# Kernel chain worked batch by batch, h turned ahead of the convolutions, three Y chunks in idle Gram banks

## The chip, the core and the metric

The kernel runs on one core of a Trainium2 chip. The metric is the device time of one execution in microseconds (us), the median of several runs; lower is better. One execution is also recorded by the hardware profiler; its views name the engines PE (TensorE), PEld (TensorE's weight loads), DVE (VectorE), ACT (ScalarE), POOL (GpSimd) and SP (SyncE).

## What is computed

32 batches of 256 rows by 512 columns go through two residual blocks over one adjacency matrix. Cut to what matters:

```
h   = relu(layernorm(x))
z_l = h W_lang^T;  z_g = h W_grav^T;  v = h W_V^T
A_l = relu(cosine(z_l, z_l)) without its diagonal
A_g = exp(-|z_g - z_g'|^2 / (2 sigma^2)) without its diagonal
K   = w * rownorm(A_l * adj) + (1 - w) * rownorm(A_g * adj)
x1  = x + (K v) W_O^T
out = x1 + (adj * adj) applied to relu(layernorm(x1)) + bias
```

## The kernel before

The weights are folded once at the start: A = W^T W for the cosine ("l") and the distance ("g") kernel, and W_V W_O in one. All large products are made from a high and a low part of each operand, so one product becomes two or three.

The batches are worked in 16 pairs. The first pair (0) and the last (15) have code of their own, pairs 1 to 14 run in a loop of two pairs a turn. Each engine has its own program; the order of its work is written out by hand, and semaphores carry what one engine needs of another (`after(engine, name, per, p, n)` waits until step n of pair p is counted under that name). TensorE, VectorE, ScalarE and GpSimd all work strictly in the order written, so a waiting instruction holds up all behind it.

For pair p the order on TensorE (lines 391 to 425) is: the **Y stage**, four chunks of Y for l and four for g (`project_y`, lines 308 and 310), with the turning of the last pair's mixed kernel (`turn_k`, line 365) ahead of the last g chunk; `attend`, the product of the last pair's kernel with V; the **Gram products** of both batches (line 327), from which the cosines and distances come; then the **V stage**: `mirror` of batch 0, V chunk 0, `mirror` of batch 1, V chunk 1, `spread_squares`, V chunk 2, `spread_norms`, V chunk 3. At the end come the four turns of the next pair's h (`turn_h_chunk`) among the four convolutions of the last pair (`convolve`).

A chunk that TensorE writes into PSUM is read by ScalarE (its high part, `split_hi`, line 487) and then by VectorE (the rest, `split_lo` and `split_y`, line 650; for h `twice_rest`, line 667); only then is its bank free. There are eight banks of 512 columns. Four are Gram banks (two for each batch), one is `rows`, and three form a ring that is used in the fixed order `PLACES`: 21 places a pair, each taking the bank of the place three before it (`bank`). Three of the four turned chunks of h go to Gram banks that are idle by then (`H_TURNED`).

`rows` holds row vectors, spread over all partitions by transposes of broadcast columns (`spread`, line 343): first the squared norms of both batches, which ScalarE copies to SBUF (`copy_sq_rows`, line 530), then, in the same bank, the inverse norms of both, which VectorE reads in `sum_cosine` (line 711).

The chain that leads to the mixed kernel runs beside the V stage. VectorE takes diagonals of the Gram matrices (line 697) and masks the cosines (line 702); GpSimd makes the inverse norms (`inverse_norms`, lines 988 and 991) and behind them adds the bias to the last pair's four chunks (`add_bias`, line 983). VectorE forms distances (line 729), ScalarE clamps them (line 536) and takes their exponential (line 540). In the next pair's Y stage VectorE sums the exponentials row by row (`sum_gauss`, reductions in line 738, then three column instructions in lines 742, 744 and 746), ScalarE scales (line 546) and VectorE mixes (line 753). There GpSimd also moves x (`move_x`, line 999) as each store to memory ends. The finished outputs (`finish`, line 784) free the ring banks of the convolutions.

Of the kernel before, what the change touches and what calls it, by code (L numbers as in the profile page):

```python
# [10 lines left out]
P = 128  # L11
# [7 lines left out]
def adjacency_block(nc, x, adj, w_lang_t, w_grav_t, w_v, w_o_t, gate_logit, log_sigma, bias, out):  # L19
# [11 lines left out]
    with ExitStack() as ctx:  # L31
# [6 lines left out]
        def sem(name):  # L38
# [5 lines left out]
        rows = ctx.enter_context(nc.psum_tensor("rows", [P, GP, N], F32))  # L44
# [10 lines left out]
        PLACES += [place for place in TURNS_AND_OUTPUTS if place[0] != "hT_lo" or place[1] not in H_TURNED]  # L55
# [39 lines left out]
        def col(name, n=C, dt=F32):  # L95
# [25 lines left out]
            mm_q q_copied mm_s dg_l dg_g nrm_c rn_ready mm_bcl kl_mask kl_sum  # L121
            mm_bcg sqb y_lin y_dist kg_exp kg_sum
# [26 lines left out]
        def ring_bank(name, j):  # L149
            if name == "hT_lo" and j in H_TURNED:  # L150
                return flat(H_TURNED[j][0])
            return ring[place_of(name, j) % 3][:]
# [86 lines left out]
        def _(pe):  # L239
# [56 lines left out]
            def project_y(p, kind, js=range(DC)):  # L296
                for j in js:
                    name = f"y{KIND[kind]}_lo"
                    dst = bank(name, j, p)
# [40 lines left out]
            def spread(column, done):  # L340
                for c in range(C):
                    b, k = divmod(c, NC)
                    mm = pe.transpose(rows[:, b, k * P:(k + 1) * P], column[:, c:c + 1].to_broadcast([P, P]), ident[:])  # L343
                mm.then_inc(S[done], 1)

            def spread_squares(p, first=False):
                if first:
                    pe.wait_ge(S["c_inexact"], 2)
                after(pe, "kl_sum", C, p - 1, C)
                after(pe, "dg_g", C, p, C)  # L350
                spread(sq, "mm_bcg")

            def spread_norms(p):
                after(pe, "sqb", 1, p, 1)
                after(pe, "rn_ready", 1, p, 1)
                spread(rn, "mm_bcl")
# [11 lines left out]
            def free_bank(name, j, p):  # L368
                if is_last(p) and (name, j) == ("out_ready", 3):
                    return bank(name, j, p, ("v_lo", C, p, 3))  # L370
# [20 lines left out]
            def one_pair(p, par, first=False, passes=None):  # L391
# [24 lines left out]
                project_v(p, (1,), first)  # L416
                spread_squares(p, first)
                project_v(p, (2,), first)
                spread_norms(p)
                project_v(p, (3,), first)  # L420
                for name, j in TURNS_AND_OUTPUTS:
                    if name == "hT_lo":
                        turn_h_chunk(p, j)
                    elif not first:
                        convolve(p, j, passes)

            def last_pair(passes):
# [13 lines left out]
                spread_squares(LAST)  # L441
                project_v(LAST, (1,), False)
                spread_norms(LAST)
# [41 lines left out]
        def _(act):  # L485
# [42 lines left out]
            def copy_sq_rows(p):  # L528
                after(act, "mm_bcg", 1, p, 1)
                act.activation(sq_b[:], rows[:], ACT.Copy).then_inc(S["sqb"], 1)  # L530
# [75 lines left out]
            def one_pair(p, par, first=False):  # L606
# [41 lines left out]
        def _(dve):  # L648
# [57 lines left out]
            def sum_cosine(p):  # L706
                after(dve, "mm_bcl", 1, p, 1)
                for c in range(C):
                    b, k = divmod(c, NC)
                    after(dve, "kl_mask", GP, p, b + 1)  # L710
                    dve.tensor_tensor_reduce(kl[b][:, k, :], kl[b][:, k, :], rows[:, b, :], 1.0, 0.0,
# [14 lines left out]
            def distance(q, b):  # L726
                after(dve, "sqb", 1, q, 1)
# [153 lines left out]
            def one_pair(p, par, first=False):  # L881
# [184 lines left out]
```

## Time and profile before

| | before |
|---|---|
| device time, median of 3 runs | 852.13 us (850.67 to 854.17) |
| the profiled execution's own time | 850.71 us |
| its span, first to last instruction | 849.0 us |
| mean granted TensorE clock, share of full speed | 0.991 |
| PE busy (share of the span) | 820.5 us (97%) |
| DVE busy | 614.8 us (72%) |
| ACT busy | 390.9 us (46%) |
| POOL busy | 254.4 us (30%) |
| chain that ended last | PE 84%, DVE 10%, ACT 3%, issue 2%, DMA 1% |

Busy is the time in which an engine had an instruction in work; matmuls overlap, so a busy PE need not be at its peak. The chain that ended last is followed back from the last instruction, at each step to what released it. Idle time of an engine that is not on that chain costs nothing.

### The profile page before, as it was taken

What the parts mean: (1) busy time and instruction counts of PE and PEld (TensorE: products, weight loads), DVE (VectorE), ACT (ScalarE), POOL (GpSimd) and SP (SyncE); (2) the same over time, 40 slices, a digit from 0 to 9 for tenths busy, and PEclk for the clock granted to TensorE, in tenths of its full rate; (3) what the DMA queues carried; (4) which work ended last, traced back from release to release, by engine and by line L of the source; (5) the groups of instructions that cost most, each with busy time, mean ns of one, the idle gap of its engine ahead of it and who ended that gap; (6) DMA issues with size and microseconds to landing.
All of it is one profiled execution on the core that took longest, in us unless ns stands there. A gap on an engine that the chain in (4) does not pass through costs nothing.

```text
span 849.0 us, 12589 instructions
## 1 busy us (share of the span) xinstructions
PE 820.5 (97%) x3965; PEld 674.3 (79%) x3965; DVE 614.8 (72%) x1678; ACT 390.9 (46%) x693; POOL 254.4 (30%) x293
## 2 busy tenths in 40 slices
PE   6989999999999999999999999999999999999974
PEld 5868888888888888888888888887888888788853
DVE  4544868777786877778686777868687777868467
ACT  3634545344535544453544535363454445354142
POOL 1002043341415134231513333151523414161034
PEclk9999999999999999999999999999999999999988
DMA  8010002020030202002020201102020200201002
GB/s 270 2 51 25 26 0 100 1 75 25 0 99 0 99 0 99 0 25 74 0 99 0 99 0 55 44 0 99 0 99 0 84 15 10 89 0 50 1 1 100
DMA packets 24147, 38.53 MB, mean 45 GB/s; under 512 B 2304, under 2 KB 6656, under 8 KB 24128
## 3 DMA queue, kind: packets, MB, share of 16 engines
q1 hardware_dynamic: 23984, 38.02, 13.3%
q0 software_dynamic: 144, 0.26, 0.1%
q8 instruction: 11, 0.18, 0.1%
q14 instruction: 8, 0.07, 0.0%
HBM read 21.50 MB, written 16.78 MB: 45 GB/s over the span
## 4 chain that ended last, share of the span: by engine, by line
PE 84%; DVE 10%; ACT 3%; issue 2%; DMA 1%; SPq 0%; POOL 0%; DVEq 0%; POOLq 0%
PE ring L243 37%; PE gram L243 22%; PE ring L308 9%; PE ring L310 5%; PE gram L336 3%; DVE kernels L738 3%; DVE y_lo L650 3%; PE gram L293 2%; PE gram L365 2%; PE rows L343 2%; DVE c_degc_g L742 1%; ACT y_hi L487 1%; DMA x<-in_w_grav_t 1%; PE ring L293 1%; DVE c_inv_g L744 1%
## 5 line engine op out<-in xcount | busy, mean ns | idle before, releaser
L487 ACT ACTIVATE y_hi<-ring 128x512 fp32r<-128x512 f32 x131 | 76.1, 592 | 98.2 <-PE ring L310 96.5
L650 DVE TENSOR_TENSOR y_lo<-ring,y_hi 128x512 fp32r<-128x512 f32 x131 | 87.2, 686 | 43.7 <-ACT y_hi L487 43.7
L526 ACT ACTIVATE q_sb<-gram 128x512 f32<-128x512 f32 x64 | 38.0, 594 | 159.3 <-PE gram L243 159.3
L243 PE MATMUL ring<-w_vo_hi,hT_hi 128*128 128x512 f32 x256 | 105.1, 411 | 0.0
L243 PE MATMUL ring<-w_vo_half,hT_lo 128*128 128x512 f32 x256 | 100.4, 392 | 0.0
L243 PE MATMUL ring<-w_vo_lo,hT_hi 128*128 128x512 f32 x256 | 100.3, 392 | 0.0
L243 PE MATMUL gram<-y_hi,hT_hi 128*128 128x512 f32 x256 | 99.7, 389 | 0.1
L650 DVE TENSOR_TENSOR v_lo<-ring,v_hi 128x512 fp32r<-128x512 f32 x64 | 44.2, 690 | 76.6 <-ACT v_hi L487 76.6
L243 PE MATMUL gram<-y_hi,hT_lo 128*128 128x512 f32 x256 | 99.7, 389 | 0.0
L243 PE MATMUL gram<-y_lo,hT_hi 128*128 128x512 f32 x256 | 99.6, 389 | 0.0
L776 DVE SCALAR_TENSOR_TENSOR h1s_lo<-h,h1s_hi 128x512 fp32r<-128x512 f32 x64 | 45.4, 712 | 48.9 <-POOL h L190 48.6
L967 POOL TENSOR_SCALAR c_ve<-mv 128x4 f32<-128x4 f32 (+1 forms) x17 | 4.5, 264 | 253.7 <-DVE mv L683 253.7
L983 POOL TENSOR_TENSOR x<-x,bias_b 128x512 f32<-128x512 f32 x60 | 76.0, 1296 | 9.8 <-DVE h1s_lo L776 9.8
L308 PE MATMUL ring<-hT_hi,a_grav_hi 128*128 128x512 f32 x256 | 74.2, 411 | 4.1 <-DVE y_lo L650 2.7
L999 POOL COPY x<-x_in 128x512 f32<-128x512 f32 x60 | 41.0, 697 | 111.2 <-DMA out<-x 111.2
L308 PE MATMUL ring<-hT_hi,a_lang_hi 128*128 128x512 f32 x256 | 69.1, 391 | 1.6 <-ACT a_grav_hi L487 1.6
L190 POOL TENSOR_SCALAR h<-x,c_rs,c_nm 128x512 f32<-128x512 f32 x60 | 68.0, 1145 | 1.5 <-DVE c_nm L688 1.5
L487 ACT ACTIVATE v_hi<-ring 128x512 fp32r<-128x512 f32 x64 | 37.5, 585 | 65.0 <-PE ring L243 65.0
L308 PEld LDWEIGHTS ring<-hT_hi,a_grav_hi 128*128 128x128 f32 x256 | 44.8, 188 | 22.1 <-DVE y_lo L650 14.8
L308 PEld LDWEIGHTS ring<-hT_hi,a_lang_hi 128*128 128x128 f32 x256 | 47.9, 188 | 12.3 <-issue 1.8
L243 PEld LDWEIGHTS gram<-y_hi,hT_hi 128*128 128x128 f32 x256 | 48.0, 188 | 10.5 <-issue 0.5
L243 PEld LDWEIGHTS ring<-w_vo_half,hT_lo 128*128 128x128 f32 x256 | 48.0, 188 | 10.4
(168 smaller groups left out, 1833.6 us busy)
## 6 DMA issues: line engine op xcount, KB each, us to landing
x_in<-in_x SPq DMA_DIRECT2D x64, 256.0 KB, 2.9
out<-x SPq DMA_DIRECT2D x60, 256.0 KB, 2.0
kernels<-in_w_lang_t SPq DMA_DIRECT2D x4, 256.0 KB, 4.3
x<-in_w_grav_t SPq DMA_DIRECT2D x4, 256.0 KB, 8.1
x_in<-in_w_v SPq DMA_DIRECT2D x1, 1024.0 KB, 8.0
q_sb<-in_w_o_t SPq DMA_DIRECT2D x1, 1024.0 KB, 10.2
out<-x_in SPq DMA_DIRECT2D x4, 256.0 KB, 3.2
bias_b<-in_bias POOLq DMA_DIRECT2D x1, 256.0 KB, 7.7
```

What stands on the lines that cost most here:

```text
L190: eng.tensor_scalar(h[:, c, :], x1_of(q)[:, c, :], rs1[:, c:c + 1], nm1[:, c:c + 1], ALU.mult, ALU.add).then_inc(S["h1_f"], 1)
L243: mm = pe.matmul(dst, lhs(a, t), rhs(b, t), start=(t == 0 and (a, b) == passes[0]), stop=(t == terms - 1 and (a, b) == passes[-1]))
L293: mm = pe.transpose(dst[:, c * P:(c + 1) * P], h[:, c, j * P:(j + 1) * P], ident[:])
L308: pe.matmul(dst, a_hi[:, t, j * P:(j + 1) * P], hT[0][:, t, :], start=(t == 0), stop=False)
L310: mm = pe.matmul(dst, a_lo[:, t, j * P:(j + 1) * P], hT[0][:, t, :], start=False, stop=(t == j))
L336: mm = pe.matmul(gram[b][k][:, kind, j * P:(j + 1) * P], q_sb[:, NC * b + j, at:at + P], ident[:], is_transpose=True, start=False, stop=Tr ...
L487: act.activation(dst, src, ACT.Copy).then_inc(S[done], 1)
L526: act.activation(q_sb[:, c, :], GRAMS[c], ACT.Copy).then_inc(S["q_copied"], 1)
L650: dve.tensor_tensor(dst, src, f(hi), ALU.subtract).then_inc(S[done], 1)
L776: dve.scalar_tensor_tensor(out=h1s[1][:, c, :], in0=h[:, c, :], scalar=0.0, in1=f(h1s[0][:, c, :]), op0=ALU.max, op1=ALU.subtract).then_in ...
L983: pool.tensor_tensor(x1[:, c, :], x1[:, c, :], bias_b[:], ALU.add).then_inc(S["x1_bias"], 1)
L999: pool.tensor_copy(x1[:, c, :], x_in[par][:, c, :]).then_inc(S["x_moved"], 1)
```

## The change

The chain from the Gram matrices to the kernel is worked per batch, not per pair. `rows` now holds the squares and the inverse norms of one batch side by side. `spread_rows` for batch 0 stands directly behind the second mirror, that for batch 1 ahead of the last V chunk. ScalarE copies and clamps each batch by itself; `gauss` of batch 1 goes behind the turned h. VectorE sums the cosines per batch, and `sum_gauss` of batch 0 moves from the next pair's Y stage into the V stage. GpSimd makes the inverse norms in two steps. All four chunks of h are turned ahead of the convolutions. Three Y chunks go to Gram banks (`Y_SPARE`), so the ring has 18 places a pair. The diff, cut:

```diff
-        rows = ctx.enter_context(nc.psum_tensor("rows", [P, GP, N], F32))
+        rows = ctx.enter_context(nc.psum_tensor("rows", [P, 2, N], F32))
-        TURNS_AND_OUTPUTS = [("hT_lo", 0), ("hT_lo", 1), ("out_ready", 0), ("hT_lo", 2), ("out_ready", 1), ("hT_lo", 3),
-                             ("out_ready", 2), ("out_ready", 3)]
+        TURNS = [("hT_lo", j) for j in range(4)]
+        OUTPUTS = [("out_ready", j) for j in range(4)]
...
+        Y_SPARE = {("yl_lo", 3): (gram[1][1], ("hT_lo", DC, 0, DC)), ("yg_lo", 1): (gram[0][1], ("hT_lo", DC, 0, 2)),
+                   ("yg_lo", 3): (gram[1][1], ("yl_lo", DC, 0, DC))}
+        PLACES = [place for place in PLACES if place not in Y_SPARE]
...
+                    if (name, j) in Y_SPARE:
+                        dst = ring_bank(name, j)
+                        reader, per, pair, n = Y_SPARE[name, j][1]
+                        after(pe, reader, per, p + pair, n)
+                    else:
+                        dst = bank(name, j, p)
...
-                    if kind == L and j == 2:
+                    if kind == L and j == 1:
                         after(pe, "hT_lo", DC, p, 3)
...
+            def spread_rows(p, b, first=False):
+                if b == 0:
+                    if first:
+                        pe.wait_ge(S["c_inexact"], 2)
+                    after(pe, "sqb", GP, p - 1, GP)
+                    after(pe, "kl_sum", C, p - 1, C)
+                else:
+                    after(pe, "sqb", GP, p, 1)
+                    after(pe, "kl_sum", C, p, NC)
+                after(pe, "dg_g", C, p, NC * (b + 1))
+                for k in range(NC):
+                    column = sq[:, NC * b + k:NC * b + k + 1].to_broadcast([P, P])
+                    pe.transpose(rows[:, 0, k * P:(k + 1) * P], column, ident[:])
+                after(pe, "rn_ready", GP, p, b + 1)
+                for k in range(NC):
+                    column = rn[:, NC * b + k:NC * b + k + 1].to_broadcast([P, P])
+                    mm = pe.transpose(rows[:, 1, k * P:(k + 1) * P], column, ident[:])
+                mm.then_inc(S["mm_rows"], 1)
...
                 mirror(p, 1)
-                project_v(p, (1,), first)
-                spread_squares(p, first)
-                project_v(p, (2,), first)
-                spread_norms(p)
+                spread_rows(p, 0, first)
+                project_v(p, (1, 2), first)
+                spread_rows(p, 1)
                 project_v(p, (3,), first)
-                for name, j in TURNS_AND_OUTPUTS:
-                    if name == "hT_lo":
-                        turn_h_chunk(p, j)
-                    elif not first:
+                for j in range(DC):
+                    turn_h_chunk(p, j)
+                if not first:
+                    for j in range(C):
                         convolve(p, j, passes)
...
@@ ScalarE, Y stage @@
+                scale_g(q, 0)
                 split_y(p, L, (0, 1))
-                scale_g(q, 0)
-                split_y(p, L, (2,))
                 scale_g(q, 1)
-                split_y(p, L, (3,))
+                split_y(p, L, (2, 3))
...
@@ ScalarE, V stage @@
-                split_hi(p, "mm_v", "v_lo", v[0], "v_hi", (0, 1))
-                copy_sq_rows(p)
+                split_hi(p, "mm_v", "v_lo", v[0], "v_hi", (0,))
+                copy_sq_rows(p, 0)
                 clamp_distance(p, 0)
+                split_hi(p, "mm_v", "v_lo", v[0], "v_hi", (1,))
+                gauss(p, 0)
+                split_hi(p, "mm_v", "v_lo", v[0], "v_hi", (2,))
+                copy_sq_rows(p, 1)
                 clamp_distance(p, 1)
-                split_hi(p, "mm_v", "v_lo", v[0], "v_hi", (2,))
-                gauss(p, 0)
-                gauss(p, 1)
                 split_hi(p, "mm_v", "v_lo", v[0], "v_hi", (3,))
                 halve(p + 1, "mm_t", lambda j: ring_bank("hT_lo", j))
+                gauss(p, 1)
...
@@ ScalarE, last pair @@
-                copy_sq_rows(LAST)
-                for b in range(GP):
-                    clamp_distance(LAST, b)
-                    gauss(LAST, b)
+                copy_sq_rows(LAST, 0)
+                clamp_distance(LAST, 0)
+                gauss(LAST, 0)
                 split_hi(LAST, "mm_v", "v_lo", v[0], "v_hi", (1,))
+                copy_sq_rows(LAST, 1)
+                clamp_distance(LAST, 1)
+                gauss(LAST, 1)
...
@@ VectorE, Y stage @@
                 split_y(p, L, (0,))
-                sum_gauss(q, 0)
+                sum_gauss(q, 1)
                 split_y(p, L, (1,))
-                sum_gauss(q, 1)
-                split_y(p, L, (2, 3))
                 mix(q, 0)
+                split_y(p, L, (2,))
                 mix(q, 1)
+                split_y(p, L, (3,))
...
@@ VectorE, V stage @@
                 mask_cosine(p, 1)
+                distance(p, 0)
+                sum_cosine(p, 0)
                 split_lo(p, "v_hi", "v_lo", v, "v_lo", (1,))
-                distance(p, 0)
+                sum_gauss(p, 0)
+                split_lo(p, "v_hi", "v_lo", v, "v_lo", (2,))
                 distance(p, 1)
-                split_lo(p, "v_hi", "v_lo", v, "v_lo", (2,))
-                sum_cosine(p)
+                sum_cosine(p, 1)
                 factor_l(p)
                 split_lo(p, "v_hi", "v_lo", v, "v_lo", (3,))
-                for name, j in TURNS_AND_OUTPUTS:
-                    if name == "hT_lo":
-                        twice_rest(p + 1, lambda j: ring_bank("hT_lo", j), (j,))
-                    elif not first:
-                        finish(q, (j,))
+                twice_rest(p + 1, lambda j: ring_bank("hT_lo", j), (0, 1, 2))
+                if not first:
+                    finish(q, (0,))
+                twice_rest(p + 1, lambda j: ring_bank("hT_lo", j), (3,))
+                if not first:
+                    finish(q, (1, 2, 3))
...
@@ GpSimd @@
-                inverse_norms(p)
+                for b in range(GP):
+                    inverse_norms(p, b)
                 if not first:
                     add_bias(q)
```

In the last pair VectorE and TensorE follow the same order by batch: `distance` and `sum_cosine` of batch 0 ahead of V chunk 1, those of batch 1 behind it.

## Rows read from the trace of the kernel before

**Rows 1.** Busy time by stretch, one loop turn; busy (x instructions), granted clock, DMA.

```profile
448.67:497.40 48.73, 48.62 (x238) 40.00 (x237) 37.03 (x103) 23.16 (x41) 16.18 (x18) 1.00 0.12 43
```

**Rows 2.** TensorE in order of time, Y stage: start, length, line, operation, count.

```profile
435.65 1.07 PE L308 MATMUL ring<-hT_hi,a_grav_hi 128*128 128x512 f32 x4
436.56 0.39 PE L310 MATMUL ring<-hT_hi,a_grav_lo 128*128 128x512 f32 x1
437.05 1.21 PE L308 MATMUL ring<-hT_hi,a_grav_hi 128*128 128x512 f32 x4
438.10 0.62 PE L310 MATMUL ring<-hT_hi,a_grav_lo 128*128 128x512 f32 x2
438.61 1.20 PE L308 MATMUL ring<-hT_hi,a_grav_hi 128*128 128x512 f32 x4
```

**Rows 3.** VectorE in order of time, Y stage of the next pair.

```profile
481.40 0.83 DVE L738 CUSTOM_DVE_ANT_0 kernels<-kernels,mask 128x256 f32<-128x256 f32 x1
...
482.27 0.45 DVE L742 TENSOR_SCALAR c_degc_g<-c_sum_g 128x2 f32<-128x2 f32 x1
...
483.70 0.42 DVE L738 CUSTOM_DVE_ANT_0 kernels<-kernels,mask 128x256 f32<-128x256 f32 x1
...
484.04 0.42 DVE L738 CUSTOM_DVE_ANT_0 kernels<-kernels,mask 128x256 f32<-128x256 f32 x1
...
485.05 0.68 DVE L650 TENSOR_TENSOR y_lo<-ring,y_hi 128x512 fp32r<-128x512 f32 x1
```

**Rows 4.** GpSimd in order of time, beside rows 3.

```profile
479.93 0.61 POOL L999 COPY x<-x_in 128x512 f32<-128x512 f32 x1 [0.51 <-DMA out<-x]
481.15 1.55 POOL L999 COPY x<-x_in 128x512 f32<-128x512 f32 x2 [0.61 <-DMA out<-x]
```

**Rows 5.** TensorE in order of time: second mirror, turns of h, next Y stage.

```profile
463.01 1.03 PE L336 MATMUL gram<-ident,q_sb 128*128 128x128 f32 x8
...
473.03 1.03 PE L293 MATMUL gram<-ident,h 128*128 128x128 f32 x8
...
478.50 1.07 PE L308 MATMUL ring<-hT_hi,a_lang_hi 128*128 128x512 f32 x4
```

**Rows 6.** VectorE in order of time, V stage.

```profile
461.31 0.75 DVE L702 SCALAR_TENSOR_TENSOR kernels<-gram,mask 128x256 f32<-128x256 f32 x2
...
465.46 0.75 DVE L702 SCALAR_TENSOR_TENSOR kernels<-gram,mask 128x256 f32<-128x256 f32 x2
...
468.05 1.41 DVE L729 SCALAR_TENSOR_TENSOR kernels<-gram,sq_b 128x256 f32<-128x256 f32 x4
...
471.66 0.41 DVE L711 CUSTOM_DVE_ANT_0 kernels<-kernels,rows 128x256 f32<-128x256 f32 x1
...
473.33 0.17 DVE L719 TENSOR_SCALAR c_degc_l<-c_deg_l 128x4 f32<-128x4 f32 x1
...
473.89 0.68 DVE L650 TENSOR_TENSOR v_lo<-ring,v_hi 128x512 fp32r<-128x512 f32 x1
474.49 1.28 DVE L667 SCALAR_TENSOR_TENSOR hT_lo<-hT_hi,gram 128x512 fp32r<-128x512 f32 x2
```

**Rows 7.** ScalarE in order of time, V stage; last two of the last pair.

```profile
468.83 1.71 ACT L536 ACTIVATE kernels<-kernels,c_sq 128x256 f32<-128x256 f32 x4 [0.93 <-DVE kernels L729]
...
809.16 0.90 ACT L536 ACTIVATE kernels<-kernels,c_sq 128x256 f32<-128x256 f32 x2
...
810.72 0.58 ACT L487 ACTIVATE v_hi<-ring 128x512 fp32r<-128x512 f32 x1
```

**Rows 8.** GpSimd in order of time, V stage: the four bias additions.

```profile
467.06 5.04 POOL L983 TENSOR_TENSOR x<-x,bias_b 128x512 f32<-128x512 f32 x4
```

**Rows 9.** VectorE in order of time, last pair.

```profile
811.33 0.69 DVE L650 TENSOR_TENSOR v_lo<-ring,v_hi 128x512 fp32r<-128x512 f32 x1 [3.04 <-ACT v_hi L487]
...
830.47 1.22 DVE L688 SCALAR_TENSOR_TENSOR c_nm<-mv,c_rs 128x2 f32<-128x2 f32 x1 [0.61 <-POOL c_rs L969]
```

**Rows 10.** GpSimd in order of time, last pair.

```profile
830.42 2.49 POOL L983 TENSOR_TENSOR x<-x,bias_b 128x512 f32<-128x512 f32 x2
```

More of the change, by code:

```diff
@@ L50, in adjacency_block @@
         PLACES = [(name, j) for name in ("yl_lo", "yg_lo", "x1_ready", "v_lo") for j in range(4)]
-        TURNS_AND_OUTPUTS = [("hT_lo", 0), ("hT_lo", 1), ("out_ready", 0), ("hT_lo", 2), ("out_ready", 1), ("hT_lo", 3),
-                             ("out_ready", 2), ("out_ready", 3)]
+        TURNS = [("hT_lo", j) for j in range(4)]
+        OUTPUTS = [("out_ready", j) for j in range(4)]
         H_TURNED = {0: (gram[0][0], 0), 1: (gram[0][1], 0), 3: (gram[1][0], 1)}
-        PLACES += [place for place in TURNS_AND_OUTPUTS if place[0] != "hT_lo" or place[1] not in H_TURNED]
+        PLACES += [place for place in TURNS + OUTPUTS if place[0] != "hT_lo" or place[1] not in H_TURNED]
+        Y_SPARE = {("yl_lo", 3): (gram[1][1], ("hT_lo", DC, 0, DC)), ("yg_lo", 1): (gram[0][1], ("hT_lo", DC, 0, 2)),
+                   ("yg_lo", 3): (gram[1][1], ("yl_lo", DC, 0, DC))}
+        PLACES = [place for place in PLACES if place not in Y_SPARE]
         assert len(PLACES) % 3 == 0
@@ L338, in mirror @@
                 mm.then_inc(S["mm_s"], 1)
[L340 to L356, printed above, removed]
+            def spread_rows(p, b, first=False):
[16 more added lines that the diff above has]
+                mm.then_inc(S["mm_rows"], 1)
             def turn_k(q, bs=range(GP)):
@@ L368, in free_bank @@
             def free_bank(name, j, p):
-                if is_last(p) and (name, j) == ("out_ready", 3):
-                    return bank(name, j, p, ("v_lo", C, p, 3))
+                if is_last(p) and (name, j) == ("out_ready", 2):
+                    return bank(name, j, p, ("v_lo", C, p, 2))
                 if not is_last(p - 1):
@@ L440, in last_pair @@
                 project_v(LAST, (0,), False)
[L441 removed]
+                spread_rows(LAST, 0)
                 project_v(LAST, (1,), False)
[L443 removed]
+                spread_rows(LAST, 1)
                 project_v(LAST, (2, 3), False)
@@ L526, in copy_q, with copy_sq_rows @@
                     act.activation(q_sb[:, c, :], GRAMS[c], ACT.Copy).then_inc(S["q_copied"], 1)
-            def copy_sq_rows(p):
-                after(act, "mm_bcg", 1, p, 1)
-                act.activation(sq_b[:], rows[:], ACT.Copy).then_inc(S["sqb"], 1)
+            def copy_sq_rows(p, b):
+                after(act, "mm_rows", GP, p, b + 1)
+                act.activation(sq_b[:, b, :], rows[:, 0, :], ACT.Copy).then_inc(S["sqb"], 1)
             def clamp_distance(q, b):
@@ L704, in mask_cosine, with sum_cosine @@
                 ins.then_inc(S["kl_mask"], 1)
[L706 to L711, printed above, removed]
+            def sum_cosine(p, b):
+                after(dve, "mm_rows", GP, p, b + 1)
+                after(dve, "sqb", GP, p, b + 1)
+                after(dve, "kl_mask", GP, p, b + 1)
+                for k in range(NC):
+                    c = NC * b + k
+                    dve.tensor_tensor_reduce(kl[b][:, k, :], kl[b][:, k, :], rows[:, 1, :], 1.0, 0.0,
                                              ALU.mult, ALU.add, sum_l[:, c:c + 1]).then_inc(S["kl_sum"], 1)
@@ L726, in distance @@
             def distance(q, b):
-                after(dve, "sqb", 1, q, 1)
+                after(dve, "sqb", GP, q, b + 1)
                 for k in range(NC):
@@ L926, in last_pair @@
                 distance(LAST, 0)
-                distance(LAST, 1)
+                sum_cosine(LAST, 0)
                 shift(before, mv1, rs1, nm1, "rstd1", "norm1")
                 v_lo(1)
-                sum_cosine(LAST)
+                distance(LAST, 1)
+                sum_cosine(LAST, 1)
                 factor_l(LAST)
@@ L983, in add_bias, with inverse_norms @@
                     pool.tensor_tensor(x1[:, c, :], x1[:, c, :], bias_b[:], ALU.add).then_inc(S["x1_bias"], 1)
-            def inverse_norms(p):
-                after(pool, "dg_l", C, p, C)
+            def inverse_norms(p, b):
+                at = slice(NC * b, NC * b + NC)
+                after(pool, "dg_l", C, p, NC * (b + 1))
                 standing_alone(pool)
-                pool.tensor_scalar(nrm2c[:], nrm2[:], 2.0 * EPS * EPS, None, ALU.max).then_inc(S["nrm_c"], 1)
-                after(pool, "nrm_c", 1, p, 1)
-                after(pool, "col_l", 4, p - 1, 4)
-                pool.tensor_tensor(rn[:], nrm2c[:], neg_half[:], ALU.pow).then_inc(S["rn_ready"], 1)
+                pool.tensor_scalar(nrm2c[:, at], nrm2[:, at], 2.0 * EPS * EPS, None, ALU.max).then_inc(S["nrm_c"], 1)
+                after(pool, "nrm_c", GP, p, b + 1)
+                if b == 0:
+                    after(pool, "col_l", 4, p - 1, 4)
+                pool.tensor_tensor(rn[:, at], nrm2c[:, at], neg_half[:, at], ALU.pow).then_inc(S["rn_ready"], 1)
             def move_x(q, par):
@@ L1029, in last_pair @@
                 move_x(before, 0)
-                inverse_norms(LAST)
+                for b in range(GP):
+                    inverse_norms(LAST, b)
                 rstd(before, mv1, ve1, rs1, "var1", "rstd1")
```

7 lines of the change are left out of this document (4 added, 3 removed).

## The prediction, made before the changed kernel was run

> **What bounds the kernel now.** I read the busy times by stretch first, then TensorE's own instructions in order of time, then those of the engines that it waited for, VectorE first, then GpSimd beside VectorE, then ScalarE. The first view shows one turn of the pair loop: 48.73 us, TensorE busy in 48.62 of them, at a granted clock of 1.00, that is 2.4 GHz [rows 1]. So TensorE bounds the loop, and there is little to win unless products are left out; the change leaves none out. What can go is the small waiting inside the Y stage. There the second chunk of Y for the distance kernel starts at 437.05, though the one product before it began at 436.56 and four products take 0.91 (435.65 to 436.56), 0.23 each: 0.26 is waiting. The third waits another 0.05 (438.10 plus two products is 438.56; it starts at 438.61), and the first four products after each wait take 1.21 and 1.20 instead of 1.07 [rows 2]. Together 0.26 + 0.05 + 0.14 + 0.13 = 0.58 a pair. The loop repeats every 48.73, so 437.05 is 485.78 in the next pair, and there the split of Y that frees the ring bank began at 485.05 and took 0.68 [rows 3]: VectorE comes last, behind the two sums of the distance kernel. One of these is slow for its own reason, below.
>
> **What goes.** Three Y chunks no longer use the ring, so the second distance chunk does not wait for a split two chunks back; the sum for the first batch and its three column instructions leave the Y stage. TensorE there needs the split of the chunk written three places before in a shorter ring, and counted with the same durations each of these is there over 2 us early. I count the whole 0.58 as gone. Pairs 2 to 15 have this wait, 14 of them: 14 x 0.58 = 8.1 us. Pair 1 I leave out: no outputs of an earlier pair stand ahead of its Y stage.
>
> **What stays the same on TensorE.** 16 turns of h, 16 mirror transposes and 8 row transposes a pair stand before and after. Eight in one block take 1.03 [rows 5]; longer blocks save at most the overlap at their ends, which I take as nothing. From the first turn to the first product of the next pair is 478.50 - 473.03 = 5.47 [rows 5], and it would stay so if nothing waits. The split of the copy of the squares into two halves costs ScalarE one more instruction, beside work.
>
> **The new wait for the norms.** The rows of the first batch now stand directly behind the second mirror, and TensorE stops there until GpSimd has its inverse norms. Batch 1's diagonals end where its masking starts, 465.46, and GpSimd is through with the norms at 467.06, where the bias additions start, 1.60 later [rows 6, 8]. Batch 0's diagonals end at 461.31 [rows 6], so its norms are there at 462.9. The second mirror starts at 463.01 and lasts 1.03 [rows 5], so the wait costs nothing, with over 0.9 of room. Two such steps instead of one add 1.3 us to GpSimd, in time when it stood idle; the second step and the bias additions behind it keep their start, 467.06.
>
> **What moves into a collision.** This term decides the sign. The sum of the distance kernel of batch 0 (two reductions that each read the kernel and the mask from SBUF, then a clamp, a reciprocal, a scaling) moves from the next pair's Y stage to the V stage. At its old place the trace shows what it does when GpSimd works beside it: the second reduction takes 0.83, where the same instruction later takes 0.42, and the clamp 0.45, where one of its kind takes 0.17 [rows 3, 6]; beside them GpSimd runs two copies, 1.55 for the two [rows 4]. So an instruction of VectorE that reads twice from SBUF, and the clamp, wait until GpSimd's instruction is nearly through, and GpSimd takes its turn between two of VectorE's. Against a bias addition it is dearer: one at 830.42 (two in 2.49) held a 128x2 instruction that began at 830.47 for 1.22 in all [rows 9, 10], to about 0.1 before that addition's end. The Trainium skill, SBUF — State Buffer, section "Who interferes with whom", states that a VectorE instruction with two SBUF inputs and a GpSimd one that reads SBUF shut each other out for a whole instruction. The trace agrees but for that 0.1; by the rule to the letter the forecast would be some 2 us later (0.12 x 14 = 1.7).
>
> Where does the moved sum fall? Counting along the pair of rows 5 to 8: masking of batch 1 ends at 465.46 + 0.75 = 466.21; two of the four distances (1.41 for four) end at 466.9; two of the four clamps on ScalarE (1.71 for four) at 467.8; the second V chunk's rounding (0.58) at 468.4, its rest (0.69) at 469.1 [rows 6, 7]. The four bias additions run from 467.06 to 472.10, 1.26 each, their ends at 468.3, 469.6, 470.8 and 472.1 [rows 8]. So the sum starts inside the second addition. The first reduction goes at 469.5, the third addition takes its turn, the second reduction goes at about 470.8, the fourth addition takes its turn, and the clamp goes last. The copies lost 0.33 for two (1.55 against twice 0.61, the length of the one before them) to the reductions [rows 4]; so the fourth addition ends at 472.4, and the clamp goes at 472.3. From the second reduction's start to the next split is 485.05 - 484.04 = 1.01 undisturbed, of which 0.47 comes ahead of the clamp; the third V chunk's rest thus starts at s = 472.3 + 0.54 = 472.8.
>
> **What the delay meets.** Behind it on VectorE, in order: that rest (0.60, the pace of 473.89 to 474.49), two distances (0.70), two cosine sums and the factors (471.66 to 473.89 is 2.23 for four sums; less two at 0.34, 1.55), the last V rest (0.60), three rests of the turned h (1.28 for two, 1.88 for three) [rows 3, 6]: 5.33, and 0.05 until TensorE sees it. The third convolution now takes the ring bank of the third turned chunk, so it starts at s + 5.38; eight more products (1.82) and the next pair's Y starts at s + 7.20. The finishing of the second output, which frees that bank, comes at s + 7.18, the same. Undisturbed, Y starts at 478.50, so up to s = 471.3 nothing is lost. At s = 472.8 it is 480.0: 1.50 lost. Per pair 1.50 - 0.58 = 0.92; pairs 1 to 14 have both the additions and a following Y stage, 14 x 0.92 = 12.9 us.
>
> Bounds: from below s = 472.2 (the additions keep their length and only the last small instruction is held): 14 x (0.90 - 0.58) = 4.5. From above s = 473.3 (the sum comes just after the second addition, so that each hold falls one addition later and the second reduction goes at about 472.3, plus 1.01): 14 x (2.00 - 0.58) = 19.9. I take 472.8 since the copies show exactly this taking of turns.
>
> **The last pair.** There ScalarE does both batches' clamps and exponentials ahead of the second V chunk, and VectorE waits 3.04 for that chunk [rows 9]. After the change only batch 0's stand ahead. Batch 1's took 809.16 to 810.72, 1.56 [rows 7], and the kernel chain to the end hangs on it: -1.5, with bounds 0 (if the distances, now after that chunk, take it back) and -3.0 (the whole idle).
>
> **The sum.** The profiled execution took 850.7 us (span 849.0 and 1.7 around it). 850.7 + 12.9 - 1.5 = 862.1; the median of the runs shown is 1.4 above that execution, so by the median 863.5. I forecast 862.5.
>
> **Rivals.**
> (a) The sum is not held: reductions against additions do not exclude one another as they do against copies, or the additions come out of step. From s = 471.3 downward there is no loss, and the kernel is faster: 850.7 - 8.1 - 1.5 = 841.1. For it: no reduction meets an addition in this trace. Against it: the 1.22 at 830.47 [rows 9].
> (b) Held twice, not three times: the clamp gets in ahead of the fourth addition. s = 470.8 + 1.01 = 471.8: 14 x (0.50 - 0.58) - 1.5 is -2.6: 848.1. For it: the clamp issues only some 0.1 behind the reduction. Against it: the copies got in exactly there.
> (c) TensorE waits for the first batch's norms with everything queued behind it (three V chunks, turns, convolutions). From 0.9 us of lateness every further 0.1 costs 14 x 0.1 = 1.4; 1.5 us late would be 8 us on top, 870. Against it: GpSimd stands idle there.
> (d) The Y wait stays, because a chunk in an idle Gram bank waits for the last rest of h: then 8.1 us more, 870. The rests of h end before the first Y chunk starts, which speaks against it.
>
> **How the numbers follow.** The forecast with its bounds (853 to 870) 0.60; (a) 0.18; (b) 0.15; (c) 0.03; (d) 0.04. The range leaves out most of (a) and the far end of (c) and (d): 845 to 871. A measurement of this kernel can tell about 0.5%, 4.3 us, from no change: slower is above 856.4, faster below 847.9. Of the forecast some 0.51 lies above 856.4 and 0.09 within; of (b) 0.06 lies below and 0.09 within. Faster 0.18 + 0.06 = 0.24, same 0.18, slower 0.51 + 0.07 = 0.58.
>
> **What would show it.** In the profile after: the first reduction, the second or the clamp of batch 0 longer than 0.42 and 0.17 beside the bias additions; TensorE idle ahead of the second and third convolutions, released by VectorE's rests; a loop pair near 49.6 us; no wait in the Y stage and the sums of batch 1 with room. Reductions of 0.42 in the V stage and a pair of 48.1 us would make the forecast wrong by (a); idle time ahead of the first rows would be (c).

## The result, and the profile after

The changed kernel took 858.65 us (median of 6 runs, 856.91 to 859.37) against 851.89 us (6 runs, 850.67 to 854.17) for the kernel before: ratio 1.0075, 95% interval 1.0056 to 1.0093. It is slower by 0.75%. The forecast was 862.5 us, the range 845 to 871. The profiled execution took 859.29 us with a span of 857.6.

The page of the kernel after, busy time of each engine and the chain that ended last:

```profile
PE 821.7 (96%) x3965; PEld 675.4 (79%) x3965; DVE 644.2 (75%) x1678; ACT 391.1 (46%) x709; POOL 266.5 (31%) x325
...
PE 46%; DVE 29%; ACT 9%; POOL 8%; issue 6%; DMA 1%; SPq 1%; POOLq 0%; DVEq 0%; ACTq 0%
```

TensorE is still busy for 96% of the span, so the busy shares hardly tell the two kernels apart. The chain does: TensorE had 84% of it before, now it has 46%, VectorE went from 10% to 29% and GpSimd from nothing to 8%. VectorE's busy time rose by 29 us (644.2 against 614.8) with 1678 instructions, as many as before: nothing was added to its work, its instructions got longer.

Busy time by stretch, kernel after, one loop pair of each parity; columns as in [rows 1], which is one pair too, half a turn of the loop:

```profile
445.41:495.00 49.59, 48.75 (x237) 40.08 (x237) 39.27 (x102) 23.15 (x42) 17.02 (x20) 1.00 0.12 42
396.13:445.41 49.28, 48.64 (x238) 40.12 (x237) 38.80 (x102) 23.12 (x42) 16.86 (x20) 1.00 0.13 43
```

Against [rows 1] the granted clock is the same 1.00, and TensorE is now idle for 0.6 to 0.8 us of a pair in which it had been idle for 0.1.

TensorE in order of time, Y stage, kernel after, which answers to [rows 2]:

```profile
488.05 1.07 PE L320 MATMUL ring<-hT_hi,a_grav_hi 128*128 128x512 f32 x4
488.96 0.39 PE L322 MATMUL ring<-hT_hi,a_grav_lo 128*128 128x512 f32 x1
489.19 1.07 PE L320 MATMUL gram<-hT_hi,a_grav_hi 128*128 128x512 f32 x4
490.09 0.62 PE L322 MATMUL gram<-hT_hi,a_grav_lo 128*128 128x512 f32 x2
490.55 1.07 PE L320 MATMUL ring<-hT_hi,a_grav_hi 128*128 128x512 f32 x4
```

The wait is gone: each block starts where the products before it leave off (488.96 + 0.23 = 489.19), and each of the three four-product blocks takes 1.07.

VectorE in order of time, V stage, kernel after, which answers to [rows 3, 6]:

```profile
467.65 0.75 DVE L718 SCALAR_TENSOR_TENSOR kernels<-gram,mask 128x256 f32<-128x256 f32 x2
...
470.52 0.69 DVE L666 TENSOR_TENSOR v_lo<-ring,v_hi 128x512 fp32r<-128x512 f32 x1 [0.78 <-ACT v_hi L500]
471.14 0.61 DVE L755 CUSTOM_DVE_ANT_0 kernels<-kernels,mask 128x256 f32<-128x256 f32 x1
...
471.68 1.49 DVE L755 CUSTOM_DVE_ANT_0 kernels<-kernels,mask 128x256 f32<-128x256 f32 x1
...
473.21 1.13 DVE L759 TENSOR_SCALAR c_degc_g<-c_sum_g 128x2 f32<-128x2 f32 x1
...
474.71 0.68 DVE L666 TENSOR_TENSOR v_lo<-ring,v_hi 128x512 fp32r<-128x512 f32 x1
...
477.52 0.68 DVE L666 TENSOR_TENSOR v_lo<-ring,v_hi 128x512 fp32r<-128x512 f32 x1
...
479.31 0.68 DVE L683 SCALAR_TENSOR_TENSOR hT_lo<-hT_hi,ring 128x512 fp32r<-128x512 f32 x1
```

GpSimd beside it, kernel after, which answers to [rows 8]:

```profile
464.09 0.71 POOL L1014 TENSOR_TENSOR c_rn<-c_nrm2c,neg_half 128x2 f32<-128x2 f32 x1
468.23 0.72 POOL L1014 TENSOR_TENSOR c_rn<-c_nrm2c,neg_half 128x2 f32<-128x2 f32 x1
468.92 5.40 POOL L1004 TENSOR_TENSOR x<-x,bias_b 128x512 f32<-128x512 f32 x4
```

Both reductions and the clamp are held: 0.61 and 1.49 where 0.42 is their own length, 1.13 where it is 0.17. They lose 0.19 + 1.07 + 0.96 = 2.22 us. GpSimd's four additions take 5.40 instead of 5.04, because a reduction goes between two of them, twice: the first two take 1.29 and 1.31, the last two 1.47 and 1.46. The clamp ends at 474.34 and the last addition at 474.32: VectorE comes free with the additions' end and not before.

TensorE, second mirror to the next Y stage, kernel after, which answers to [rows 5]:

```profile
465.19 1.03 PE L348 MATMUL gram<-ident,q_sb 128*128 128x128 f32 x8
466.06 0.38 PE L365 MATMUL rows<-ident,c_sq 128*128 128x128 f32 x2
...
475.19 1.03 PE L300 MATMUL gram<-ident,h 128*128 128x128 f32 x8
...
478.26 0.50 PE L250 MATMUL ring<-h1s_hi,adj_hi 128*128 128x512 f32 x1 [0.24 <-DVE v_lo L666]
...
480.05 0.51 PE L250 MATMUL ring<-h1s_hi,adj_hi 128*128 128x512 f32 x1 [0.60 <-DVE hT_lo L683]
...
482.03 1.20 PE L320 MATMUL ring<-hT_hi,a_lang_hi 128*128 128x512 f32 x4
```

The first rows follow the second mirror without a wait. The convolutions wait for VectorE, and the next Y starts 6.84 us after the first turn (482.03 - 475.19) instead of 5.47.

Where the time went, by the start of `turn_k` in each pair, profiled executions (us):

| stretch | before | after | difference |
|---|---|---|---|
| start of the span to the first `turn_k` | 99.71 | 96.43 | -3.3 |
| 14 loop pairs | 681.8 (48.70 each) | 692.2 (49.45 each) | +10.5 |
| last pair, to the last `turn_k` | 38.48 | 36.88 | -1.6 |
| last `turn_k` to the end | 29.1 | 32.1 | +3.0 |
| span | 849.0 | 857.6 | +8.6 |

The loop carries the loss. Its two neighbours are gains, and the end is looked at below.

### The profile page after: what moved, and what is told of

Its sections match the earlier page's. It is cut to its first block, busy times and chain, and to the rows that moved or that the text cites. A ratio compares the mean times of both kernels' runs of the same rounds, so it can differ in the third digit from the quotient of the medians.

```text
span 857.6 us, 12669 instructions
## 1 busy us (share of the span) xinstructions
PE 821.7 (96%) x3965; PEld 675.4 (79%) x3965; DVE 644.2 (75%) x1678; ACT 391.1 (46%) x709; POOL 266.5 (31%) x325
## 4 chain that ended last, share of the span: by engine, by line
PE 46%; DVE 29%; ACT 9%; POOL 8%; issue 6%; DMA 1%; SPq 1%; POOLq 0%; DVEq 0%; ACTq 0%
PE ring L250 16%; PE ring L320 9%; POOL h L197 8%; DVE st L688 5%; PE gram L320 5%; PE gram L250 5%; ACT h L523 5%; PE ring L322 4%; PE gram L322 4%; DVE kernels L755 3%; DVE v_lo L666 3%; DVE kernels L746 2%; DVE hT_lo L683 2%; ACT v_hi L500 2%; DVE c_degc_g L759 2%
## 5 line engine op out<-in xcount | busy, mean ns | idle before, releaser
L1004 POOL TENSOR_TENSOR x<-x,bias_b 128x512 f32<-128x512 f32 x60 | 81.0, 1383 | 8.3 <-DVE h1s_lo L793 8.3
L500 ACT ACTIVATE y_hi<-ring 128x512 fp32r<-128x512 f32 x83 | 49.3, 595 | 73.8 <-PE ring L322 73.5
L666 DVE TENSOR_TENSOR y_lo<-ring,y_hi 128x512 fp32r<-128x512 f32 x83 | 57.0, 688 | 31.4 <-ACT y_hi L500 30.2
L1022 POOL COPY x<-x_in 128x512 f32<-128x512 f32 x60 | 38.7, 647 | 132.2 <-DMA out<-x 130.3
L250 PE MATMUL ring<-h1s_hi,adj_hi 128*128 128x512 f32 x122 | 53.5, 438 | 11.7 <-DVE hT_lo L683 8.3
L549 ACT ACTIVATE kernels<-kernels,c_sq 128x256 f32<-128x256 f32 x64 | 29.1, 502 | 73.9 <-DVE kernels L746 73.9
L666 DVE TENSOR_TENSOR y_lo<-gram,y_hi 128x512 fp32r<-128x512 f32 x52 | 35.8, 689 | 27.6 <-ACT y_hi L500 27.6
L250 PEld LDWEIGHTS gram<-y_hi,hT_lo 128*128 128x128 f32 x256 | 48.1, 188 | 10.0
L250 PEld LDWEIGHTS gram<-y_lo,hT_hi 128*128 128x128 f32 x256 | 48.1, 188 | 9.9
```

Of the source, the lines that this page charges most:

```text
L250: mm = pe.matmul(dst, lhs(a, t), rhs(b, t), start=(t == 0 and (a, b) == passes[0]), stop=(t == terms - 1 and (a, b) == passes[-1]))
L500: act.activation(dst, src, ACT.Copy).then_inc(S[done], 1)
L666: dve.tensor_tensor(dst, src, f(hi), ALU.subtract).then_inc(S[done], 1)
L1004: pool.tensor_tensor(x1[:, c, :], x1[:, c, :], bias_b[:], ALU.add).then_inc(S["x1_bias"], 1)
L1022: pool.tensor_copy(x1[:, c, :], x_in[par][:, c, :]).then_inc(S["x_moved"], 1)
```

## The experiments

The theory: the loss is the collision of batch 0's sum with the bias additions, nothing else. Three experiments take the collision away at three different places, so that what they share is the collision alone: the sum, the additions' work, the additions' position. They ran on one chip, against 851.71 us for the kernel before.

**The sum put back** into the next pair's Y stage; all else of the change stays; only the scaling and the mixing in that stage move along with it.

```diff
 VectorE, Y stage
                 split_y(p, L, (0,))
+                sum_gauss(q, 0)
+                split_y(p, L, (1,))
                 sum_gauss(q, 1)
-                split_y(p, L, (1,))
-                mix(q, 0)
                 split_y(p, L, (2,))
-                mix(q, 1)
+                mix(q, 0)
                 split_y(p, L, (3,))
+                mix(q, 1)
...
 VectorE, V stage
-                sum_gauss(p, 0)
...
 ScalarE, Y stage
-                scale_g(q, 0)
                 split_y(p, L, (0, 1))
+                scale_g(q, 0)
+                split_y(p, L, (2,))
                 scale_g(q, 1)
-                split_y(p, L, (2, 3))
+                split_y(p, L, (3,))
```

> Changed kernel with one step undone: the distance kernel's sum of batch 0 goes back from the V stage to the next pair's Y stage. Theory A (the sum meets the bias additions): the third V chunk's rest starts some 1.9 us earlier, the waits of 0.24 and 0.60 ahead of the second and third convolutions go, a loop pair falls from 49.43 to about 48.0 us, 14 x 1.4 = 20 us in all: about 839 us. Theory B (the shorter ring and the turns ahead of the convolutions make TensorE wait whatever VectorE does there): the waits stay, 857 to 860 us. If the Y stage cannot hide two sums, its old wait comes back: 839 + 8 = 847 us.

Measured: 838.39 us, ratio to before 0.984 (0.981 to 0.987), loop pair 48.08. In its trace the four additions again take their undisturbed 5.05 (GpSimd in order of time):

```profile
460.29 5.05 POOL L1005 TENSOR_TENSOR x<-x,bias_b 128x512 f32<-128x512 f32 x4
```

**The additions cut** to the first of 512 columns in the loop; most of the bias is left out of the output.

```diff
-            def add_bias(q, cs=range(C)):
+            def add_bias(q, cs=range(C), n=D):
...
-                    pool.tensor_tensor(x1[:, c, :], x1[:, c, :], bias_b[:], ALU.add).then_inc(S["x1_bias"], 1)
+                    pool.tensor_tensor(x1[:, c, :n], x1[:, c, :n], bias_b[:, :n], ALU.add).then_inc(S["x1_bias"], 1)
...
-                    add_bias(q)
+                    add_bias(q, n=1)
```

> Changed kernel, but the loop's bias additions on GpSimd add only the first of 512 columns (so most of the bias is left out of the loop's pairs); nothing else is moved. Theory A: reductions back to 0.42 and the clamp to 0.17 in the V stage, a loop pair of about 48.0 us, about 839 us. Theory B: the sum still stands in the V stage and the ring is the same, so 855 to 860 us. If half of the loss is the 1.35 us that the sum itself takes there, the pair falls only to 48.7: 849 us.

Measured: 838.63 us, ratio 0.9845 (0.9811 to 0.9878), loop pair 48.08. The sum stands where the change put it, and nothing holds it (VectorE in order of time):

```profile
460.84 0.42 DVE L755 CUSTOM_DVE_ANT_0 kernels<-kernels,mask 128x256 f32<-128x256 f32 x1
...
461.19 0.42 DVE L755 CUSTOM_DVE_ANT_0 kernels<-kernels,mask 128x256 f32<-128x256 f32 x1
...
461.65 0.17 DVE L759 TENSOR_SCALAR c_degc_g<-c_sum_g 128x2 f32<-128x2 f32 x1
```

**The additions moved ahead**, all work kept: one before batch 0's norms, three between the two steps of norms.

```diff
-                for b in range(GP):
-                    inverse_norms(p, b)
                 if not first:
-                    add_bias(q)
+                    after(pool, "h1_lo", C, q, C)
+                    add_bias(q, (0,))
+                inverse_norms(p, 0)
+                if not first:
+                    add_bias(q, (1, 2, 3))
+                inverse_norms(p, 1)
```

> Changed kernel, all work kept: on GpSimd the first bias addition goes ahead of batch 0's inverse norms and the other three ahead of batch 1's, so that they end before the moved sum starts. Theory A: additions end about 0.6 us after the distances of batch 0 start, the sum is undisturbed, a loop pair of about 48.0 us, 839 us. Theory B: 857 to 860 us. If GpSimd's later norms now hold TensorE at the rows, each 0.1 us costs 1.4 us in all.

Measured: 838.29 us, ratio 0.9842 (0.9813 to 0.9872), loop pair 48.08. GpSimd, then VectorE, in order of time:

```profile
453.18 1.29 POOL L1004 TENSOR_TENSOR x<-x,bias_b 128x512 f32<-128x512 f32 x1 [0.89 <-DVE h1s_lo L793]
...
455.56 3.78 POOL L1004 TENSOR_TENSOR x<-x,bias_b 128x512 f32<-128x512 f32 x3
459.72 0.72 POOL L1014 TENSOR_TENSOR c_rn<-c_nrm2c,neg_half 128x2 f32<-128x2 f32 x1
```

```profile
461.51 0.43 DVE L755 CUSTOM_DVE_ANT_0 kernels<-kernels,mask 128x256 f32<-128x256 f32 x1
...
461.86 0.42 DVE L755 CUSTOM_DVE_ANT_0 kernels<-kernels,mask 128x256 f32<-128x256 f32 x1
...
462.32 0.17 DVE L759 TENSOR_SCALAR c_degc_g<-c_sum_g 128x2 f32<-128x2 f32 x1
...
463.18 0.69 DVE L666 TENSOR_TENSOR v_lo<-ring,v_hi 128x512 fp32r<-128x512 f32 x1 [0.22 <-ACT v_hi L500]
```

The additions end at 459.34, ahead of the first reduction at 461.51, and the third V rest at 463.18 waits for ScalarE, not for the sum.

What follows from the three: whichever partner of the collision is moved or emptied, the pair takes 48.08 and the kernel 838.3 to 838.6. The collision costs 49.45 - 48.08 = 1.37 a pair, 14 x 1.37 = 19.2 us, and the whole loss with it. Without it the change is worth 1.6%, and the version with the additions ahead, which keeps every part of the change, is faster than both kernels.

The first of the three shows one thing more. With both sums back in the Y stage (the second reduction there again held, 0.83) TensorE has no wait in it, and the pair is as short as with the sum in the V stage. The second distance chunk starts straight behind the product before it (TensorE in order of time, the sum put back):

```profile
478.82 0.39 PE L322 MATMUL ring<-hT_hi,a_grav_lo 128*128 128x512 f32 x1
479.04 1.07 PE L320 MATMUL gram<-hT_hi,a_grav_hi 128*128 128x512 f32 x4
```

So the spare banks alone take the Y wait away. Moving the sum won nothing and brought the whole collision.

**Three additions left late**, one ahead: is it the number of times that the sum is held, or the late additions' share of the work, that sets the price?

```diff
-                for b in range(GP):
-                    inverse_norms(p, b)
                 if not first:
-                    add_bias(q)
+                    after(pool, "h1_lo", C, q, C)
+                    add_bias(q, (0,))
+                inverse_norms(p, 0)
+                inverse_norms(p, 1)
+                if not first:
+                    add_bias(q, (1, 2, 3))
```

> Changed kernel with one of the four bias additions ahead of the norms, three behind, from about 468.9 to 472.7 in the changed kernel's loop pair where the moved sum starts at 471.1. By the count of turns: the first reduction is held briefly, the second until the last addition is through, the clamp not at all; the third V chunk's rest starts at 473.6 instead of 474.7, TensorE's Y stage at most 0.2 us late, a loop pair of 48.1 to 48.3 us against 49.45 with four late and 48.08 with none: 839 to 841 us. If the loss goes evenly with the number of additions, three late cost three quarters: a pair of 49.1 us, 853 us.

Measured: 843.79 us, ratio 0.9909 (0.9881 to 0.9938; 851.34 for the kernel before on this chip), loop pair 48.52. That is nearer to the count of holds than to an even share, but above it. VectorE, then GpSimd, in order of time:

```profile
465.03 0.63 DVE L755 CUSTOM_DVE_ANT_0 kernels<-kernels,mask 128x256 f32<-128x256 f32 x1
...
465.59 1.49 DVE L755 CUSTOM_DVE_ANT_0 kernels<-kernels,mask 128x256 f32<-128x256 f32 x1
...
467.12 0.17 DVE L759 TENSOR_SCALAR c_degc_g<-c_sum_g 128x2 f32<-128x2 f32 x1
...
467.67 0.68 DVE L666 TENSOR_TENSOR v_lo<-ring,v_hi 128x512 fp32r<-128x512 f32 x1
```

```profile
462.81 3.98 POOL L1004 TENSOR_TENSOR x<-x,bias_b 128x512 f32<-128x512 f32 x3
```

With no fourth addition left, the clamp goes free: two holds instead of three. What was missing for the exact price is the slack. In the pairs shown, the third V rest starts 2.38 us before the first turn of h with the additions ahead (463.18; the turn at 465.56), 1.42 before it here (467.67; 469.09), and 0.48 before it in the changed kernel (474.71; 475.19); the next Y starts 5.43, 5.90 and 6.84 after that turn. From here to the changed kernel the rest is 0.94 later and Y 0.94 later: one for one. From the additions ahead to here the rest is 0.96 later and Y only 0.47: the first 0.5 us are free.

**The start.** The table shows 3.3 us won before the loop, of which the prediction says nothing. In order of time on TensorE, first pair, before the change and after it:

```profile
43.18 1.20 PE L308 MATMUL ring<-hT_hi,a_grav_hi 128*128 128x512 f32 x4 [0.64 <-DVE y_lo L650]
...
48.50 1.55 PE L308 MATMUL ring<-hT_hi,a_grav_hi 128*128 128x512 f32 x4 [2.08 <-DVE y_lo L650]
49.85 1.91 PE L310 MATMUL ring<-hT_hi,a_grav_lo 128*128 128x512 f32 x4
```

```profile
43.01 1.07 PE L320 MATMUL gram<-hT_hi,a_grav_hi 128*128 128x512 f32 x4
...
45.96 1.07 PE L320 MATMUL gram<-hT_hi,a_grav_hi 128*128 128x512 f32 x4
```

Before, the second and the fourth distance chunk wait 0.64 and 2.08 for a ring bank, and the products behind the longer wait take up to 1.8 times as long: the granted clock is 0.58 from 48.50 to 52.40. After, these two chunks are the ones in Gram banks, neither waits, and the clock stays at 1.00. To try it, the first pair's last three distance chunks were made to wait for the splits that they would need in the old ring.

```diff
+                    if kind == G and isinstance(p, int) and p == 0 and j > 0:
+                        pe.wait_ge(*((S["yl_lo"], 3), (S["yl_lo"], 4), (S["yg_lo"], 1))[j - 1])
```

> Changed kernel with the ring's old waits put back in the first pair's Y stage alone (second to fourth chunk of the distance kernel wait for the split two or three chunks back), the banks as after the change. If the 3.4 us by which the first Gram products start earlier come from the three Y chunks in Gram banks, they are lost: 858.6 + 3.4 = 862 us. If they come from the weights' arrival or another chance of the start: 858.6 us, no change.

Measured: 862.17 us, ratio 1.0106 (1.0068 to 1.0144), first `turn_k` at 100.95 instead of 96.43, loop pair 49.47. TensorE in order of time:

```profile
44.30 1.17 PE L322 MATMUL gram<-hT_hi,a_grav_hi 128*128 128x512 f32 x4 [0.73 <-DVE y_lo L668]
...
49.61 1.61 PE L322 MATMUL gram<-hT_hi,a_grav_hi 128*128 128x512 f32 x4 [2.08 <-DVE y_lo L668]
51.02 1.91 PE L324 MATMUL gram<-hT_hi,a_grav_lo 128*128 128x512 f32 x4
```

The waits, the slow products and the time come back, 3.5 us by the medians: the gain at the start is the spare banks'. Its size is better read from the last preparation of the distance weights on TensorE (line 279 before, at 32.57; line 286 after, at 33.20), as executions reach that point some 2 us apart. From there to the first `turn_k` it is 67.14 us before, 63.23 after, 63.24 to 63.32 in the six other runs with the changed kernel's first pair, and 67.39 with the waits put back. So the banks are worth 3.9 us here; the table shows 3.3 because the profiled execution after the change came to that point 0.6 later.

**The end.** The last `turn_k` follows a shorter wait than before (3.71 against 5.28), yet the way from it to the end was 3.0 us longer. By stretch, first the kernel before and then the one after, from that `turn_k` to the last slow product and then some 6.6 us on; the clock is the third column from the right:

```profile
819.95:823.88 3.93, 3.81 (x13) 2.99 (x14) 3.73 (x7) 3.70 (x7) 2.51 (x2) 0.50 0.00 0
823.88:830.50 6.62, 6.62 (x29) 5.11 (x27) 4.17 (x9) 0.08 (x1) 1.92 (x4) 0.99 0.00 0
```

```profile
825.54:832.89 7.35, 7.03 (x21) 5.27 (x21) 4.36 (x8) 3.78 (x7) 2.89 (x2) 0.54 0.00 0
832.89:839.50 6.61, 5.71 (x25) 4.37 (x23) 5.42 (x11) 0.56 (x1) 3.35 (x4) 0.99 0.00 0
```

At 0.50 and 0.54 TensorE is at 1.2 GHz for all or nearly all of the stretch: 3.9 us of work in the one execution, most of 7.4 in the other. Read in steps of half a microsecond, the slow stretches themselves are about equally long but lie differently: before, from about 817.1, inside the wait, to 823.9; after, from about 826.2, when `turn_k` was already running, to 833.0. Of the 3.0 us, 1.6 stand at the first convolution behind these stretches that waits for VectorE (12.39 us after that `turn_k` before the change, 14.01 after it). The other 1.4 come in the last 7 us or so, where the clock is 0.92 before (842.00 to the end) and 0.72 after (850.00 to the end). Is that the change, or the execution? Sixteen products that nobody reads were put into the wait, first in the changed kernel:

```diff
+                after(pe, "kl_sum", C, LAST, C)
+                for t in range(16):
+                    pe.matmul(flat(rows), hT[0][:, 0, 0:P], w_vo[0][:, 0, :], start=True, stop=True)
                 turn_k(LAST)
```

> Changed kernel with 16 idle products (into the bank of the rows, read by nobody) in TensorE's wait of 3.7 us ahead of the last turning of the mixed kernel. In the profiled execution of the changed kernel TensorE ran at 1.2 GHz for 7.3 us behind that wait, in that of the kernel before for 3.9 us, and the end took 32.1 us against 29.1 from that turning. Theory A (the end is longer by the slower clock after a wait, not by the change): the turning takes 1.03 instead of 1.91, the stretch to the end falls to about 28 us, about 855 us. Theory B (VectorE, ScalarE and GpSimd set the end whatever TensorE's clock is): 858 us, no change.

Measured: 857.99 us (854.88 to 858.64), ratio 1.0068 (1.0045 to 1.009). The profiled execution was the fastest of them, 854.88. In it the clock holds behind the products and falls after the next long wait, 3.70 us (by stretch, from the last `turn_k`, and from the first product after that wait):

```profile
825.02:832.00 6.98, 6.21 (x29) 4.63 (x30) 5.76 (x11) 3.66 (x7) 2.91 (x2) 1.00 0.00 0
841.67:845.20 3.53, 3.53 (x8) 2.45 (x8) 3.38 (x6) 1.52 (x2) 2.23 (x2) 0.50 0.40 149
```

Then the products went into both waits, on top of the additions ahead:

```diff
+                for t in range(14):
+                    pe.matmul(flat(rows), hT[0][:, 0, 0:P], w_vo[0][:, 0, :], start=True, stop=True)
                 for j in range(C):
                     convolve(PAIRS, j, passes)
```

> The version with the bias additions ahead of the norms, with the 16 idle products as well and 14 more in the wait ahead of the last pair's first convolution. By theory A 838.3 - 3 to 5 = 834 us; by theory B 838 us.

Measured: 837.49 us (836.23 to 839.14), ratio 0.983 (0.9805 to 0.9854). The slow spell moved to the wait after that, where the first product, at 827.44, again takes 0.77 behind 3.54 us of idling. Products in the waits mend the clock in the place where they stand, but the medians moved by 0.7 and 0.8 us only (the ratios to the kernel before by 0.0007 and 0.0012), inside the spread of the runs: that they save time is not shown, and my expectation for both was too low. What is shown is that the way from the last `turn_k` to the end differs between executions that are alike there: 29.2 us with three additions late, 29.5 with the additions ahead, 29.7 with the sum put back, 31.6 with the additions cut, 32.1 in the changed kernel, 32.3 with the first pair's waits put back. The kernel before took 29.1. Most of the 3.0 is therefore the execution's; whether some of it is the change's stays open.

## Why the prediction was right, and where it was off

**The sum not held, or held twice: not so.** Each of the three instructions was held, in the order foretold. Counted from the additions' start (467.06 in [rows 8], 468.92 after), the first reduction was to go at +2.4 and went at +2.4 (471.14 + 0.61 - 0.42), the second at +3.7 and +3.8, the clamp at +5.2 and +5.2, the third V rest at +5.74 and +5.79. So what the copies did to the sum in the Y stage [rows 3, 4] was the right model for the additions. The Trainium skill, SBUF — State Buffer, section "Who interferes with whom", adds that an instruction of the clamp's kind can contend with GpSimd as well, when its operands meet certain conditions; the trace agrees, 0.17 to 1.13 on two columns.

**The price of the collision, mis-sized.** The prediction put 1.50 a pair; the runs give 1.37. The additions were to keep their start, 1.60 after batch 1's masking [rows 6, 8]; they start 1.27 after it (468.92 - 467.65), because the norms on two columns take 0.72 where four took 1.03 before. That is 0.33 less. On the other side the rest came 0.05 later behind the additions, and the next Y 7.32 after the rest (482.03 - 474.71), not 7.20: 1.50 - 0.33 + 0.05 + 0.12 = 1.34. That is the pair shown, the dearer of the two parities. Against the 5.43 from the first turn to the next Y with the additions ahead, it takes 6.84, and a pair of the other parity 6.63: 1.41 and 1.20, 1.31 on average. The first products of Y, slower behind the waits, make up the missing 0.06 (from the start of Y to `turn_k` 10.11 and 10.01, 10.00 with the additions ahead).

**The Y wait: right in size, though one of its two reasons was not needed.** 0.58 a pair was counted as gone. From the start of Y to `turn_k` TensorE took 10.57 before, and takes 10.00 with the additions ahead: 0.57. Two small errors partly cancel beside it: pair 2 was counted and had no such wait (its stretch of the loop took 48.22, the others 48.73 or 48.74), and the rest of the pair, whose longer blocks of transposes the prediction put at nothing, is 0.09 shorter. Together the mean pair without the collision is 48.70 - 48.08 = 0.62 shorter. The prediction named two reasons, the banks and the sum that leaves; the sum put back shows that the banks are enough. With the price that makes 1.37 - 0.62 = 0.75 a pair, 14 x 0.75 = 10.5, for the 12.9 forecast. The rival in which the wait stays is refuted by the Y stage of after, the one in which TensorE waits for norms by the rows at 466.06.

**The last pair: right.** -1.5 was forecast, -1.6 measured. VectorE's wait for the second V chunk, 3.04 in [rows 9], is 0.70:

```profile
813.37 0.69 DVE L666 TENSOR_TENSOR v_lo<-ring,v_hi 128x512 fp32r<-128x512 f32 x1 [0.70 <-ACT v_hi L500]
```

**The first pair: left out.** The prediction counts from pair 0, so its pair 1, left out with a reason, is the second, and there it was right: in the kernel before, the second distance chunk of that pair follows the product before it without a wait (96.53 + 0.23 = 96.76). Pair 0 it does not name at all, which puts its gain at nothing without a reason: that is the step that failed. The Y stage of pair 0 had waits of its own, of 0.64 and 2.08 us, and a stretch at 1.2 GHz behind the longer one; I had read the waits of one loop pair and carried them over. It hid 3.3 to 3.9 us of gain, and rival (a) at 841.1 was 3 us too high for that reason: with no collision the runs give 838.3.

**The sum again, with what was measured:** 850.7 + 10.5 - 1.6 - 3.3 + 3.0 (the end, this execution) = 859.3, the profiled execution's time, as it must be, since these are the rows of the table. The forecast of 862.5 lies 3.9 above the median: +2.4 from the price and +3.3 from the start, less 1.8 that lies in the end and in where the profiled executions stand to their medians. That the last took back a third of the other two is luck.

## What to carry to other kernels

Before an instruction of VectorE is moved to a stretch where VectorE has room, ask whether the move is needed at all (here it was not), and look at what GpSimd does in that stretch: the room was there, as the additions ahead show, and the moved sum still lost 2.2 us a pair to work that stood beside it. When a change moves two engines' work side by side, try the order of both; here GpSimd's additions could go ahead at no price, which turned 0.75% lost into 1.6% won. Read the first and the last turn of a loop for themselves, since banks whose wait costs 0.6 us a pair in the steady state cost 3.9 at the start.

## What the runs showed that I had not expected

- Small column instructions are not free beside GpSimd. A clamp on two columns, 0.17 us long, waited until the last addition was nearly through and took 1.13; with one addition fewer behind the norms it took 0.17.
- Halving the columns of GpSimd's power does not halve it: 0.72 us on 128x2 (line 1014 of the kernel after) against 1.01 on 128x4 (its line 998). Two steps cost more than one, but the second ends sooner, and with it whatever is queued behind it.
- A spell at 1.2 GHz costs by what it falls on. Behind a wait of 5.28 us it began 2.8 us before the wait's end, behind one of 3.71 only 0.6 us after it, and the work then ran slow for 3.9 us in the one execution and for nearly 7 in the other. The same code took from 29.2 to 32.3 us for the end of the program: a difference of 3 us there, in one profiled execution, is no evidence on a change.
